# A graph attention and four transformer layers on one core: the first slab in two halves, b2 added later, the last head pair written out, and the last attention by token and destination blocks

## Chip, cores and metric

One core of one Trainium2 chip. The metric is the device time of one execution in microseconds (us), as the median of several runs; lower is better.

## What is computed

256 nodes (tokens) of 768 features pass two stages, each with a residual sum around it.

```
h   = layernorm(x)
h   = elu(gat(h, W1, a_src1, a_dst1, b1))     # 8 heads of 768, 8192 edges
x1  = x + gat(h, W2, a_src2, a_dst2, b2)      # 1 head of 768
out = x1 + ffn(layernorm(x1))                 # 4 layers: 12-head attention, ReLU FFN, in layers 1 and 3 a mixture of 8 experts
```

`gat` projects the nodes (`h @ W`), forms a score per edge, `leaky_relu(alpha_s[src] + alpha_d[dst])`, takes a softmax over the edges that end in one node, and sums the source nodes' features with these weights.

## The kernel before

**Precision.** Weights and activations are split into a high and a low part; a product is three matmuls (high by high, high by low, low by high). ACT copies the high part (`w_hi`, L392), DVE subtracts to get the low one (`w_lo`, L694; activations at L718, L720, L823).

**Weights** come in slabs of 128 x 2304 through a ring of four buffers (`raw`, `w_hi`, `w_lo`). SP issues the loads in order (L309 to L324): x in two blocks, the identity, slabs 0 to 3, and each later slab once the low part of the slab that had its buffer is done. `split` on ACT waits for the load and for the buffer to be used up; `split` on DVE waits for ACT's.

**The order of the work** is written out by hand, one instruction stream per engine, with semaphores between them. An engine that waits holds up everything behind it in its stream.

**Start.** ACT's queue issues `idx_i` (sources), `idx_i` (destinations) and `iota`, the latter spread to 128 partitions (L381 to L383). DVE takes statistics of x, POOL raises the variance to the power of -1/2 (`power`, L347), meanwhile DVE casts indices and iota (`index_pairs`, L848), then normalises x (L741). PE turns it, ACT and DVE split it, and DVE compares indices with the iota (`one_hots`, L855, 16 tables) of which PE counts the edges of each pair of nodes (`count_edges`, L1305, in between the first projections). A matmul of 32 rows (L1296) expands the relative position bias.

**Heads.** `features` projects x with W1 of a head in four groups (two column halves by two token blocks, 18 matmuls each), `alphas` on DVE forms both dot products per node (L753, L759), ACT spreads the source sums (`row_spread`, L423), PE turns them into a row (`source_row`, L1239), DVE adds, takes the leaky ReLU and the maximum (`graph_max`, L769 to L781), ACT exponentiates (L430), DVE weights by the edge counts and divides (`graph_norm`, L793 to L806), PE turns the weights (`turn_weights`, L1246), ACT copies them, PE aggregates (`aggregate`, L1262). The ELU runs in three parts over ACT and DVE (`elu_all`, L443, L812, L448, L818, L452, L823). `second_features` multiplies with the rows of W2 that belong to the head and adds up in banks 0 to 3. Two heads run per turn of a loop, in DVE's and ACT's streams three turns; PE's last pairs are written out. Head i's ELU and W2 run beside head i+2's projection. Before the loop DVE adds b2 to the residual (L893).

**Last graph attention** (head number GH). When banks 0 to 3 hold the projection, ACT copies the four groups (L417), and the same steps as in a head follow, undivided: the weights aren't divided by their sum, this is done with the sum into x1 (L921). PE runs filler matmuls (`keep_busy`, L1175) while it waits. Each group is added to the residual and taken into the statistics (L924), POOL's `power(2)` follows, DVE normalises into `res` (L741), and the first dense layer begins (first matmul at 306.9 us).

**Dense layers.** Two pairs of layers in a loop; nothing of it is touched but the filler count in front of it (15).

## Time and profile before

| | us |
|---|---|
| median of 3 runs (719.34 to 720.0) | 719.83 |
| the profiled execution, its own time | 716.37 |
| its span, first to last instruction | 714.7 |
| PE busy | 674.9 (94%) |
| DVE busy | 500.3 (70%) |
| ACT busy | 396.9 (56%) |
| mean granted clock of TensorE | 0.992 |

Span and rows come from the profiled execution, 3.46 us faster than the median. In a timeline each line is start, duration, engine, line of the kernel, operation, output <- input; in brackets the idle time of the engine before it and what ended that. PE is the matmul, PEld its weight load, POOL is GpSimd, SP the engine that issues most loads. A busy PE counts filler too.

### The profile page before, as it was taken

The numbers are of one execution on the slowest core, as the hardware profiler recorded it, in microseconds if no ns is written. First come the engines' busy times: TensorE is split into PE (matmuls) and PEld (weight loads), VectorE is DVE, ScalarE is ACT, GpSimd is POOL, SyncE is SP. The second block draws the span as 40 slices with busy tenths as digits, with TensorE's granted clock in tenths as the row PEclk, the third lists the DMA queues.
The fourth block names the chain that finished last, engine by engine and source line by source line (L and its number), as shares of the span: only waits on it lengthen the run. The fifth ranks groups of instructions, "written<-read, shape, count | busy, mean of one in ns | idle before, by whom it ended". The sixth has DMA issues, their size and how long they took to land.

```text
span 714.7 us, 12482 instructions
## 1 busy us (share of the span) xinstructions
PE 674.9 (94%) x4388; PEld 619.7 (87%) x4388; DVE 500.3 (70%) x1188; ACT 396.9 (56%) x715; POOL 15.6 (2%) x29
## 2 busy tenths in 40 slices
PE   7998999999999899999998999999799989999994
PEld 5998999999999889788887988899798878888894
DVE  6978859678685965588735886377487538864585
ACT  4343654747456365177536666476465547655663
POOL 1000000000000000010000000000000000000000
PEclk9999999999999999999999999999999999999998
DMA  8834345373544714073331433216253404452121
GB/s 306 290 113 177 133 177 215 132 265 113 200 143 166 255 66 188 0 270 118 133 133 41 168 144 133 83 68 219 79 188 125 158 2 140 148 196 83 31 103 45
DMA packets 15644, 102.72 MB, mean 144 GB/s; under 512 B 2548, under 2 KB 2848, under 8 KB 6112
## 3 DMA queue, kind: packets, MB, share of 16 engines
q1 hardware_dynamic: 12400, 91.35, 35.8%
q0 software_dynamic: 1936, 9.86, 3.5%
q10 hardware_dynamic: 1248, 0.74, 0.5%
q8 instruction: 35, 0.57, 0.3%
q14 instruction: 25, 0.20, 0.1%
HBM read 101.13 MB, written 0.81 MB: 143 GB/s over the span
## 4 chain that ended last, share of the span: by engine, by line
issue 66%; PE 25%; DVE 5%; ACT 2%; POOL 1%; DMA 1%; ACTq 0%; DVEq 0%; POOLq 0%
PE bank L1168 6%; PE bank L1170 6%; PE bank L1169 6%; PE bank L1262 3%; PE bank L1305 2%; DVE w_lo L694 1%; DMA iota<-in_iota 1%; POOL rs_out L347 1%; DVE prod L753 1%; DVE elu L855 0%; ACT elu L443 0%; ACT elu L448 0%; PE bank L1246 0%; DVE elu L812 0%; ACT w_hi L392 0%
## 5 line engine op out<-in xcount | busy, mean ns | idle before, releaser
L392 ACT ACTIVATE w_hi<-raw 128x2304 fp32r<-128x2304 f32 (+2 forms) x82 | 161.5, 1990 | 14.4 <-PE bank L1170 13.2
L694 DVE TENSOR_TENSOR w_lo<-raw,w_hi 128x2304 fp32r<-128x2304 f32 (+3 forms) x61 | 142.2, 2333 | 20.6 <-ACT w_hi L392 19.9
L1168 PE MATMUL bank<-act_hi,w_hi 128*128 128x256 f32 (+2 forms) x384 | 115.0, 300 | 7.1 <-DVE act_lo L720 5.0
L1168 PE MATMUL bank<-w_hi,hid_hi 128*128 128x384 f32 (+1 forms) x328 | 112.9, 344 | 2.8 <-DVE hid_lo L1130 2.3
L1168 PE MATMUL bank<-w_hi,act_hi 128*128 128x384 f32 x312 | 108.9, 349 | 3.2 <-ACT h_nat L417 1.4
L1170 PE MATMUL bank<-act_hi,w_lo 128*128 128x256 f32 (+2 forms) x384 | 108.8, 283 | 2.2 <-issue 2.2
L1170 PE MATMUL bank<-w_hi,hid_lo 128*128 128x384 f32 (+1 forms) x328 | 110.0, 335 | 0.0
L1169 PE MATMUL bank<-w_lo,hid_hi 128*128 128x384 f32 (+1 forms) x328 | 109.8, 335 | 0.0
L1169 PE MATMUL bank<-act_lo,w_hi 128*128 128x256 f32 (+2 forms) x384 | 108.6, 283 | 0.0
L1170 PE MATMUL bank<-w_hi,act_lo 128*128 128x384 f32 x312 | 105.1, 337 | 0.0
L1169 PE MATMUL bank<-w_lo,act_hi 128*128 128x384 f32 x312 | 105.1, 337 | 0.0
L1168 PEld LDWEIGHTS bank<-act_hi,w_hi 128*128 128x128 f32 (+2 forms) x384 | 72.9, 190 | 18.6 <-DVE act_lo L720 9.5
L1170 PEld LDWEIGHTS bank<-act_hi,w_lo 128*128 128x128 f32 (+2 forms) x384 | 73.0, 190 | 2.4 <-issue 2.4
L1169 PEld LDWEIGHTS bank<-act_lo,w_hi 128*128 128x128 f32 (+2 forms) x384 | 73.1, 190 | 0.0
L568 ACT ACTIVATE prob<-prob,nmax 128x256 f32<-128x256 f32 x96 | 47.7, 498 | 42.0 <-DVE nmax L948 42.0
L1168 PEld LDWEIGHTS bank<-w_hi,hid_hi 128*128 128x128 f32 (+1 forms) x328 | 61.6, 188 | 5.5 <-DVE hid_lo L1130 3.0
L1168 PEld LDWEIGHTS bank<-w_hi,act_hi 128*128 128x128 f32 x312 | 59.0, 189 | 8.3 <-issue 4.0
L1169 PEld LDWEIGHTS bank<-w_lo,hid_hi 128*128 128x128 f32 (+1 forms) x328 | 61.7, 188 | 0.0
L1170 PEld LDWEIGHTS bank<-w_hi,hid_lo 128*128 128x128 f32 (+1 forms) x328 | 61.6, 188 | 0.0
L1169 PEld LDWEIGHTS bank<-w_lo,act_hi 128*128 128x128 f32 x312 | 59.2, 190 | 0.2
L1170 PEld LDWEIGHTS bank<-w_hi,act_lo 128*128 128x128 f32 x312 | 59.1, 189 | 0.0
L706 DVE TENSOR_TENSOR w_lo<-raw,w_hi 128x1152 fp32r<-128x1152 f32 x40 | 54.1, 1351 | 1.0
(146 smaller groups left out, 938.9 us busy)
## 6 DMA issues: line engine op xcount, KB each, us to landing
raw<-in_slabs SPq DMA_DIRECT2D x74, 1152.0 KB, 5.2
av<-in_avec POOLq DMA_DIRECT2D x8, 768.0 KB, 4.4
bias<-dist_dram POOLq DMA_DIRECT2D x1, 2304.0 KB, 9.9
raw<-in_slabs SPq DMA_DIRECT2D x6, 288.0 KB, 2.9
res<-in_x SPq DMA_DIRECT2D x2, 384.0 KB, 3.6
av<-in_a POOLq DMA_DIRECT2D x1, 768.0 KB, 4.5
out<-v_nat SPq DMA_DIRECT2D x2, 384.0 KB, 2.4
raw<-in_slabs SPq DMA_DIRECT2D x2, 312.0 KB, 3.1
```

The costliest lines, as they stand in the source:

```text
L347: nc.gpsimd.tensor_tensor(rs_out[:, :], rs_in[:, :], minus_half[:, :], ALU.pow)\
L392: nc.scalar.activation(w_hi[0:rows, r, 0:n], raw[0:rows, r, 0:n], ACT.Copy)\
L568: nc.scalar.activation(prob[:, b, qb, :], prob[:, b, qb, :], ACT.Exp, scale=-1.0, bias=nmax[:, b, qb:qb + 1], accum_out=psums[:, b, qb:qb ...
L694: nc.vector.tensor_tensor(w_lo[0:rows, r, 0:n], raw[0:rows, r, 0:n], w_hi[0:rows, r, 0:n].bitcast(F32), ALU.subtract)\
L706: ins = nc.vector.tensor_tensor(w_lo[:, r, at], raw[:, r, at], w_hi[:, r, at].bitcast(F32), ALU.subtract)
L753: ins = nc.vector.tensor_tensor_reduce(out=prod[:, 2 * v + tok, :], in0=h_nat[:, buf, tok, cols(half)], in1=av[:, v, cols(half)], scale=1. ...
L1168: nc.tensor.matmul(to, a_hi, b_hi, start=start, stop=False)
L1169: nc.tensor.matmul(to, a_hi, b_lo, start=False, stop=False)
L1170: return nc.tensor.matmul(to, a_lo, b_hi, start=False, stop=stop)
L1262: last = nc.tensor.matmul(halves(banks[p])[:, c, :], h_nat[:, buf, s, (2 * p + c) * P:(2 * p + c + 1) * P], gpT[:, buf, s, :], start=s == ...
L1305: last = nc.tensor.matmul(bank[2 + b][:, 0:N], onehot[n % 4][:, k, b * P:(b + 1) * P, 1], onehot[n % 4][:, k, :, 0], start=False, stop=False)
```

## The change

Four edits go together.

1. **Start.** The iota's load goes first on ACT's queue. Slab 0 is loaded and split in two halves with semaphores of their own, and the first group's first three chunks wait for the first half alone. Two one-hot tables, not three, go ahead of it on DVE; the distance matmul moves behind the first group, and two count blocks instead of one stand before the second group. On ACT the split of slab 1 and the first copy go ahead of the distance copy.
2. **b2** is added behind the last ELU and the split of slab 32, not before the head loop.
3. **The last head pair** is written out on DVE. For head 7 both halves of the dot products precede the split of slab 28, and the split of slab 29 stands between the maximum and the weights. `graph_norm` of head 7 then precedes the whole ELU of head 6.
4. **Last graph attention.** The groups of the last projection run in the order 0, 2, 1, 3 (both halves of token block 0 first). DVE takes dot products block by block, the last group from PSUM, writes the broadcast source sums itself, and PE turns the first block's row before the last group. Scores, maxima, exponentials, weights, turns and copies run by destination block, and so do the aggregation, the statistics and the power on POOL. ACT copies the last group only after DVE's sums. Filler counts change from 9, 17, 2, 15 to 5, 13, 1, 13.

```diff
-            for r in range(RING):
+            sp.dma_start(raw[:, 0, 0:SLAB // 2], slabs[0, :, 0:SLAB // 2]).then_inc(first_loaded, 16)
+            sp.dma_start(raw[:, 0, SLAB // 2:], slabs[0, :, SLAB // 2:]).then_inc(raw_loaded[0], 16)
+            for r in range(1, RING):
...
-            power(2)
+            pool.wait_ge(var0_ready, 1)
+            nc.gpsimd.tensor_tensor(rs_out[:, 0:1], rs_in[:, 0:1], minus_half[:, 0:1], ALU.pow)\
+                .then_inc(rstd0_ready, 1)
+            pool.wait_ge(rs_ready, 2)
...
+            act.dma_start(iota[:, :], iota_in.partition_broadcast(P)).then_inc(idx_loaded, 16)
             act.dma_start(idx_i[:, 0, :], src.rearrange("(p c) -> p c", p=P)).then_inc(idx_loaded, 16)
             act.dma_start(idx_i[:, 1, :], dst.rearrange("(p c) -> p c", p=P)).then_inc(idx_loaded, 16)
-            act.dma_start(iota[:, :], iota_in.partition_broadcast(P)).then_inc(idx_loaded, 16)
...
-            for g in range(4):
+            for g in (0, 2, 1, 3):
+                if g == 3:
+                    act.wait_ge(alpha_ready, GH + 2)
                 h_copy(GH, g, GNN_SLABS - 2, 0, g)
-            row_spread(GH)
-            graph_exp(GH)
-            graph_pT(GH, 0)
+            for b in range(NB):
+                act.wait_ge(gmax_ready, GH + 1 + b)
+                nc.scalar.activation(z_sb[:, b, :], e_sb[:, b, :], ACT.Exp, scale=-1.0,
+                                     bias=gmax[:, b:b + 1]).then_inc(gexp_ready, 1)
...
             layernorm(res, h_nat[:, 0], 1, nx_ready, index_pairs)
-            for n in range(3):
-                one_hots(n)
+            one_hots(0)
+            one_hots(1)
             act_low(0, 0)
-            split(0, 0)
+            dve.wait_ge(first_hi_ready, 1)
+            nc.vector.tensor_tensor(w_lo[:, 0, 0:SLAB // 2], raw[:, 0, 0:SLAB // 2],
+                                    w_hi[:, 0, 0:SLAB // 2].bitcast(F32), ALU.subtract).then_inc(first_lo_ready, 1)
             act_low(0, 1)
...
-            dve.wait_ge(small_loaded, 5 * 16)
-            for b in range(NB):
-                ins = nc.vector.tensor_tensor(res[:, b, :], res[:, b, :], b2_sb[:, :], ALU.add)
-            own.link(ins)
-            with own.loop(0, (GH - 2) // 2, 2 * (2 + 2 + 3)) as it:
+            def head_pair(it, last=False):
+
                 for u in range(2):
...
                     alphas(i + 2, u, 0)
-                    split(i * 4 + 8, 0)
-                    alphas(i + 2, u, 1)
-                    split(i * 4 + 9, 1)
+                    if last and u == 1:
+                        alphas(i + 2, u, 1)
+                        split(i * 4 + 8, 0)
...
             graph_max(GH - 1)
-            elu_all(GH - 2, between=lambda: graph_norm(GH - 1))
+            split(GNN_SLABS - 3, 1)
+            graph_norm(GH - 1)
+            elu_all(GH - 2)
...
+            for tok in range(NB):
+                for half in range(2):
+                    g = 2 * half + tok
+                    if g < 3:
+                        dve.wait_ge(h_ready, GH * 4 + (half + 2 * tok + 1))
+                        source = h_nat[:, 0, tok, cols(half)]
+                    else:
+                        dve.wait_ge(slab_used, GNN_SLABS)
+                        source = bank[g][:, 0:HALF]
+                    hold(g)
+                    for v in range(2):
+                        ins = nc.vector.tensor_tensor_reduce(
+                            out=prod[:, 2 * half + v, :], in0=source, in1=av[:, v, cols(half)],
...
+                        if half == 1 and v == 0:
+                            own.link(ins)
+                            nc.vector.tensor_scalar(srcrow[:, tok, :], apart[:, tok, 0:1].to_broadcast([P, P]),
+                                                    apart[:, tok, 1:2], None, ALU.add).then_inc(row_ready, 1)
...
-                for g in range(4):
+                for g in (0, 2, 1, 3) if last_head else range(4):
...
-            count_edges(0, 3)
-            features(0, 1, 0, groups=(0,), ready=lambda c: pe.wait_ge(act_lo_ready, c + 1))
-            count_edges(3, 4)
+            count_edges(0, 2)
+            pe.wait_ge(first_lo_ready, 1)
+            by_tokens(0, 0, act_hi, act_lo, bank[4][:, 0:HALF], chunks=range(3),
+                      ready=lambda c: pe.wait_ge(act_lo_ready, c + 1))
+            pe.wait_ge(lo_ready[0], 1)
+            by_tokens(0, 0, act_hi, act_lo, bank[4][:, 0:HALF], chunks=range(3, KC),
+                      ready=lambda c: pe.wait_ge(act_lo_ready, c + 1)).then_inc(h_part, 1)
+            pe.wait_ge(rel_loaded, 2 * 16)
+            nc.tensor.matmul(bank[0][0:H, 0:REL], rel_sb[:, :], buckets[:, :], start=True, stop=True)\
+                .then_inc(dist_full, 1)
+            count_edges(2, 4)
...
-            second_features(GH - 1, GH, 2, last_head=True, hi=act_hi, lo=act_lo)
-            keep_busy(9)
-            source_row(GH, wait_y=False)
-            keep_busy(17)
-            turn_weights(GH)
-            keep_busy(2)
-            pe.wait_ge(gpT_ready, GH + 1)
-            for g in range(4):
-                half, d = divmod(g, 2)
+            second_features(GH - 1, GH, 2, last_head=True, hi=act_hi, lo=act_lo,
+                            between=lambda: last_row(0))
+            keep_busy(5)
+            last_row(1)
+            keep_busy(13)
+            for d in range(NB):
+                pe.wait_ge(gp_ready, GH + 1 + d)
                 for s in range(NB):
-                    last = nc.tensor.matmul(bank[g][:, 0:HALF], gpT[:, 0, s, d * P:(d + 1) * P],
-                                            h_nat[:, 0, s, cols(half)], start=s == 0, stop=s == NB - 1)
-                last.then_inc(agg2_full, 1)
+                    last = nc.tensor.transpose(halves(4 + d)[:, s, 0:P],
+                                               e_sb[:, d, s * P:(s + 1) * P], ident[:, :])
+                last.then_inc(gpT_full, 1)
+            keep_busy(1)
...
```

## Rows read from the trace of the kernel before

**Rows 1.** Busy by stretch: us, PE, PEld, DVE, ACT, POOL, clock, DMA share, GB/s.

```profile
2.30:5.20 2.90, 2.90 (x15) 2.10 (x14) 1.02 (x2) 1.28 (x1) 0.00 (x0) 1.00 0.83 297
5.30:7.25 1.95, 1.95 (x15) 1.55 (x14) 1.45 (x5) 0.00 (x0) 0.28 (x1) 1.00 0.51 136
68.20:71.50 3.30, 3.30 (x13) 3.30 (x12) 2.12 (x4) 2.38 (x5) 0.00 (x0) 0.55 0.05 22
73.50:243.90 170.40, 170.40 (x964) 166.62 (x964) 130.29 (x284) 97.81 (x130) 2.64 (x5) 1.00 0.49 176
243.90:287.60 43.70, 39.90 (x219) 37.93 (x219) 28.57 (x61) 23.20 (x35) 0.53 (x1) 1.00 0.41 154
245.80:249.20 3.40, 3.40 (x21) 3.40 (x22) 3.37 (x4) 0.00 (x0) 0.28 (x1) 1.00 1.01 416
```

**Rows 2.** Transfers: engine, number, KB each, median us to landing.

```profile
res<-in_x SPq DMA_DIRECT2D x2, 384.0 KB, 3.6
...
iota<-in_iota ACTq DMA_DIRECT2D x1, 128.0 KB, 6.7
```

**Rows 3.** Timeline of the start, POOL, DVE and PE.

```profile
6.96 0.69 POOL L347 TENSOR_TENSOR rs_out<-rs_in,minus_half 128x2 f32<-128x2 f32 x1 [5.53 <-DVE rs_in L735]
...
8.54 0.23 DVE L848 CAST idx_b<-idx_i 128x128 bf16<-128x128 int32 x1 [1.73 <-DMA iota<-in_iota]
...
9.14 1.65 DVE L741 TENSOR_SCALAR h_nat<-res,mv,rs_out 128x384 f32<-128x384 f32 x4
...
10.71 3.49 DVE L855 TENSOR_TENSOR elu<-iota_b,idx_b 128x2048 bf16<-128x2048 bf16 x3
...
15.11 2.55 DVE L694 TENSOR_TENSOR w_lo<-raw,w_hi 128x2304 fp32r<-128x2304 f32 x1
...
12.66 1.02 PE L1296 MATMUL bank<-buckets,rel_sb 32*12 32x511 f32 x2 [0.94 <-DMA buckets<-in_buckets]
...
20.95 1.09 PE L1305 MATMUL bank<-x 128*128 128x256 bf16 x8
```

**Rows 4.** Timeline of the first head's ELU, DVE and PE.

```profile
63.02 1.82 DVE L893 TENSOR_TENSOR res<-res,b_sb 128x768 f32<-128x768 f32 x2
...
65.08 0.43 DVE L812 TENSOR_SCALAR elu<-elu 128x512 f32<-128x512 f32 x1 [0.24 <-DVE res L893]
...
66.95 0.44 PE L1239 MATMUL bank<-ident,srcrow 128*128 128x128 f32 x2 [1.91 <-ACT elu L443]
...
73.49 0.44 PE L1168 MATMUL bank<-w_hi,act_hi 128*128 128x384 f32 x1 [1.40 <-ACT h_nat L417]
```

**Rows 5.** Timeline of the last two heads, PE, DVE and ACT.

```profile
245.76 0.44 PE L1239 MATMUL bank<-ident,srcrow 128*128 128x128 f32 x2 [1.81 <-ACT srcrow L423]
...
254.18 0.66 PE L1246 MATMUL bank<-ident,e_sb 128*128 128x128 f32 x4 [1.40 <-DVE e_sb L806]
...
251.96 0.43 DVE L812 TENSOR_SCALAR elu<-elu 128x512 f32<-128x512 f32 x1 [1.88 <-ACT elu L443]
...
276.18 0.69 DVE L823 TENSOR_TENSOR act_lo<-elu,act_hi 128x512 fp32r<-128x512 f32 x1 [0.70 <-ACT act_hi L452]
...
278.20 2.56 DVE L694 TENSOR_TENSOR w_lo<-raw,w_hi 128x2304 fp32r<-128x2304 f32 x1 [1.32 <-ACT w_hi L392]
...
255.89 0.62 ACT L452 ACTIVATE hid_hi<-elu 128x512 fp32r<-128x512 f32 x1
```

**Rows 6.** Timeline of the last graph attention, ACT, DVE and PE.

```profile
287.66 0.49 ACT L417 ACTIVATE h_nat<-bank 128x384 f32<-128x384 f32 x1 [2.63 <-PE bank L1170]
...
290.41 0.88 DVE L769 TENSOR_SCALAR z_sb<-bank,alpha 128x256 f32<-128x256 f32 x2 [0.98 <-PE bank L1239]
...
292.86 0.91 ACT L430 ACTIVATE z_sb<-e_sb,gmax 128x256 f32<-128x256 f32 x2 [2.98 <-DVE gmax L781]
...
295.98 5.43 PE L1358 MATMUL bank<-h_nat,gpT 128*128 128x384 f32 x16 [0.24 <-ACT gpT L435]
...
297.66 0.62 DVE L921 SCALAR_TENSOR_TENSOR x<-bank,grec,res 128x384 f32<-128x384 f32 x1 [2.68 <-PE bank L1358]
```

More of the change, by code:

```diff
@@ L503, in _ @@
             act_high(0, 0)
-            split(0, 0, first=True)
+            act.wait_ge(first_loaded, 16)
+            nc.scalar.activation(w_hi[:, 0, 0:SLAB // 2], raw[:, 0, 0:SLAB // 2], ACT.Copy).then_inc(first_hi_ready, 1)
             act_high(0, 1)
+            act.wait_ge(raw_loaded[0], 16)
+            nc.scalar.activation(w_hi[:, 0, SLAB // 2:], raw[:, 0, SLAB // 2:], ACT.Copy).then_inc(hi_ready, 1)
+            split(0, 1, first=True)
+            h_copy(0, 0, 0, 0, 4)
             act.wait_ge(dist_full, 1)
             nc.scalar.activation(dist[:, :], bank[0][0:H, 0:REL], ACT.Copy).then_inc(dist_ready, 1)
-            split(0, 1, first=True)
-            h_copy(0, 0, 0, 0, 4)
             split(0, 2, first=True)
@@ L903, in _ @@
                     alphas(i + 2, u, 0)
-                    split(i * 4 + 8, 0)
-                    alphas(i + 2, u, 1)
-                    split(i * 4 + 9, 1)
+                    if last and u == 1:
+                        alphas(i + 2, u, 1)
+                        split(i * 4 + 8, 0)
+                    else:
+                        split(i * 4 + 8, 0)
+                        alphas(i + 2, u, 1)
+                        split(i * 4 + 9, 1)
+            with own.loop(0, GH // 2 - 2, 2 * (2 + 2 + 3)) as it:
+                head_pair(it)
+            head_pair(GH // 2 - 2, last=True)
             graph_max(GH - 1)
-            elu_all(GH - 2, between=lambda: graph_norm(GH - 1))
+            split(GNN_SLABS - 3, 1)
+            graph_norm(GH - 1)
+            elu_all(GH - 2)
             split(GNN_SLABS - 2, 2)
@@ new lines, in _ @@
+            dve.wait_ge(row_full, GH + 1)
+            dve.wait_ge(gpT_full, GH)
+            for b in range(NB):
+                dve.wait_ge(alpha_ready, GH + 1 + b)
+                own.link(nc.vector.tensor_scalar(z_sb[:, b, :], bank[7][:, 0:N], alpha[:, 1, b:b + 1], None, ALU.add))
+                own.link(nc.vector.scalar_tensor_tensor(e_sb[:, b, :], z_sb[:, b, :], 0.2, z_sb[:, b, :],
+                                                        ALU.mult, ALU.max))
+                hold(H)
+                nc.vector.tensor_tensor_reduce(
+                    out=e_sb[:, b, :], in0=e_sb[:, b, :], in1=mask[:, b, :], scale=-1.0, scalar=BIG,
+                    op0=ALU.add, op1=ALU.min, accum_out=gmax[:, b:b + 1]).then_inc(gmax_ready, 1)
@@ new lines, in _ @@
+            for b in range(NB):
+                dve.wait_ge(gexp_ready, GH * 2 + (b + 1))
+                nc.vector.tensor_tensor_reduce(
+                    out=e_sb[:, b, :], in0=z_sb[:, b, :], in1=count[:, b, :], scale=1.0, scalar=0.0,
+                    op0=ALU.mult, op1=ALU.add, accum_out=gsum[:, b:b + 1]).then_inc(gp_ready, 1)
+            dve.wait_ge(gp_ready, GH + NB)
+            own.link(nc.vector.tensor_scalar(gsum[:, :], gsum[:, :], 1e-16, None, ALU.add))
+            own.link(nc.vector.reciprocal(grec[:, :], gsum[:, :]))
@@ new lines, in _ @@
+            for tok in range(NB):
+                for half in range(2):
+                    dve.wait_ge(agg2_full, 2 * tok + (half + 1))
+                    own.link(nc.vector.scalar_tensor_tensor(x1[:, tok, cols(half)], bank[2 * half + tok][:, 0:HALF],
+                                                            grec[:, tok:tok + 1], res[:, tok, cols(half)],
+                                                            ALU.mult, ALU.add))
+                    ins = nc.vector.bn_stats(stats[:, tok, half, :], x1[:, tok, cols(half)])
+                own.link(ins)
+                own.link(nc.vector.bn_aggr(mv[:, tok, :], stats[:, tok, :, :]))
+                nc.vector.tensor_scalar(rs_in[:, tok:tok + 1], mv[:, tok, 1:2], 1e-5, None, ALU.add)\
+                    .then_inc(rs_ready if tok else var0_ready, 1)
@@ L926, in _ @@
-            layernorm(x1, res, 2, res_ready)
+                if half == 0:
+                    dve.wait_ge(rstd_ready if tok else rstd0_ready, 2 if tok else 1)
+                nc.vector.tensor_scalar(res[:, tok, cols(half)], x1[:, tok, cols(half)], mv[:, tok, 0:1],
+                                        rs_out[:, tok:tok + 1], ALU.subtract, ALU.mult).then_inc(res_ready, 1)
             def rms_start(m):
@@ L1294, in _ @@
                 turn_half(0, half, h_nat[:, 0])
-            pe.wait_ge(rel_loaded, 2 * 16)
-            nc.tensor.matmul(bank[0][0:H, 0:REL], rel_sb[:, :], buckets[:, :], start=True, stop=True)\
-                .then_inc(dist_full, 1)
             def count_edges(first, end):
@@ L1407, in row_of_rms @@
                 last.then_inc(row2_full, 1)
-            keep_busy(15)
+            keep_busy(13)
             turn_tokens(1, 0)
```

62 lines of the change are left out of this document (43 added, 19 removed).

## Prediction

> **What bounds the kernel now.** I read the stretches first. From 73.5 to 243.9 us TensorE is busy for all of its 170.4 us at full clock, so in the repeated heads no other engine sets the pace, and a shift of TensorE at 73.5 comes out unchanged at 243.9. Ahead of it and behind it TensorE waits: it is busy 39.90 of 43.7 us at the end of the heads [rows 1], and in the last graph attention it runs filler between single steps of a chain over three engines. The four edits lie in exactly these places, so each is priced by the wait it touches, and the sum over the waits is the shift of everything behind 306.9, where nothing is edited but the filler count.
>
> Then I read the transfers of the start [rows 2] and, in order of time, what each engine waited for: at the start [rows 3], where the loop over the heads begins [rows 4], where it ends [rows 5], and in the last attention [rows 6].
>
> **The start.** DVE stood idle 1.73 us, to 8.54, for the iota, whose transfer is the last of three on ACT's queue and takes 6.7 us; the reciprocal root that the layer norm needs was there at 6.96 + 0.69 = 7.65 [rows 2, 3]. So the normalised x begins at N = 9.14 and could begin at 7.7, were the indices and the iota in by 7.0. But the iota now goes ahead of everything on that queue and flies beside x, which also sets N. How much x loses to it, no row shows directly. Bounds: nothing (N = 7.7), or 2 us (N = 9.7), because in the 1.95 us when the iota was the main thing in flight the engines moved 136 GB/s instead of 297 [rows 1], so little else got through. I take the middle of 7.7 and 9.14, N = 8.4, as the index loads behind the iota are small and x is only partly beside it. The Trainium skill ("DMA: Bandwidth & Descriptors", section on queues, rings and completion order) says that each DMA engine takes turns between the queues that have work, packet by packet; by it alone x would give up turns for every iota packet, and the sum would be that of the second rival below.
>
> From N the edits are arithmetic. New, on DVE: 1.57 to the first one-hot table (10.71 - 9.14), two tables of 3.49 / 3 each, three low parts of x of 0.95 (14.2 to 15.11), half of the 2.55 us split, three low parts, half a split: N + 8.35. The second half of the first matmul group, half of the 3.2 us from 17.7 to 20.95, ends at N + 9.95; then the distance matmul (1.02), formerly in the idle time before, and two count blocks of 1.09, where one stood before: the second group starts at N + 13.15. Before: 20.95 + 1.09 = 22.04, N + 12.9 [rows 3]. So the rearrangement itself costs 0.25 and N gives 0.75: **-0.5**, between -1.2 (N = 7.7) and +0.8 (N = 9.7). SP issues one load more ahead of slabs 1 to 3; DVE reaches slab 1 only after N + 12, so that is covered.
>
> **b2.** The two adds of b2, 1.82 us, stood on DVE just before the first head's ELU minimum, whose input was ready: minimum at 65.08 instead of 63.02. TensorE waited 1.91 for the ELU behind it, then 1.40 for the copy behind the whole ELU chain [rows 4]. The chain moves forward by 65.08 - 63.02 = 2.06. But TensorE's first wait vanishes and is not gone: it reaches the second one 1.9 us earlier, and there waits some 3.0 us in one piece (the group behind the first wait takes 3.2 at full clock, like the one from 17.7 to 20.95, and ends near 68.4 instead of 73.49 - 1.40 = 72.1; the copy comes at 73.49 - 2.06 = 71.43). After the wait of 1.91 the granted clock was 0.55 from 68.2 to 71.5, that is mostly 1.2 GHz, and that slow stretch cost nothing, because the copy was awaited anyway; after the wait of 1.81 at 245.76 it stayed 1.00 [rows 1, 5]. A wait of 3.0 is beyond both, so I expect the slow stretch again, now in dense work: (1 - 0.55) x 3.3 = 1.5 us lost. **-0.55**, between -2.06 (full clock) and -0.3. At its new place, after the last slab split and before the last dot products, the add delays the first token's source row (below).
>
> **The last pair of heads.** Written out, it puts the dot products of head 7 ahead of the split of slab 28 (2.55, as at the start [rows 3]). Its scores come 2.5 us earlier, so the 1.81 wait at 245.76 is gone. The split of slab 29 now fills the time of the exponentials, and the weights follow at once, where DVE had idled 1.88 and done a minimum (0.43): 2.3 us earlier. TensorE comes 1.8 earlier and waits 0.9 instead of 1.40 [rows 5]. What counts behind it is the ELU chain, since TensorE then waits for the last low part of head 7 at 276.18. In the new order the first minimum of head 6 comes no sooner (the weights, some 1.8 from 252.39 to TensorE's 254.18, are ahead of it), but the weights no longer stand between first and second minimum; I follow ACT: exponential, bias, copy of the weights and exponential in one run from 251.9, and the high part starts near 254.6 instead of 255.89, the third part follows 1.45 earlier, and so do both slab splits and the whole of head 7. **-1.45**, between -0.9 (only ACT's gain up to the second phase is kept) and -2.3 (all of the gain of the weights).
>
> **The last attention.** Before: the last group's copy at 287.66, scores at 290.41, aggregation at 295.98, first result on DVE at 297.66 [rows 6]. New:
> - Ahead of the last group stands the first token's row. The last low part of head 7 ends at 276.87 - 1.45 = 275.4; DVE's split of slab 32 follows 1.3 later [rows 5] and ends at 279.3, b2 at 281.1, and three products of at most 0.62 and the row itself, some 0.2, at 283.1. TensorE, with a third of a group (1.1) and two groups of 3.2 behind that low part, less 0.1, is there at 282.8: 0.3 of waiting, and 0.1 to 0.2 for the transposes: +0.4.
> - Behind the last group DVE reads PSUM itself. Product, row, second product, sum: 0.62 (the 384 wide PSUM form of 297.66 as bound) + 0.3 + 0.62 + 0.2 = 1.75, against 2.75 by copy, products, spread and transposes: -1.0.
> - By destination block the scores, 2.45 for both before (290.41 to 292.86), take two runs of 1.3 on DVE; behind them lie the first block's weighting (0.44, as one of the two sums at 290.41), two transposes (0.44, as at 245.76) and half a copy (0.45, an estimate from 0.49 for 384 columns), while the exponentials run beside: aggregation 3.95 after the scores instead of 5.57: -1.65.
> - Behind: DVE paces the four blocks as before (0.62 and the statistics each), gains two small operations (+0.4) and takes the first block's power off the path (0.69 [rows 3] less what the second block's still costs): -0.15.
>
> **-2.4**, between -1.4 (1 us of links and semaphores that I don't see) and -3.0 (no wait for the row). ACT's last copy now waits for the sums; behind it are the exponentials, which need the scores, later still.
>
> **Sum.** -0.5 - 0.55 - 1.45 - 2.4 = -4.9. The profiled execution took 716.37 us, so it would take 711.5. The median of the runs stands 3.46 above it, 719.83, and the same shift gives **714.9**.
>
> **The rivals.**
> - *Full clock at the head of the loop.* The 3.1 us wait isn't followed by a slow stretch. For it: 1.81 was not [rows 1, 5]. Against: 1.91 was. -6.4, 713.4.
> - *The iota holds up x.* N = 9.7 and the start loses 0.8. For it: the 136 GB/s [rows 1]. Against: x lands in 3.6 us beside the index loads [rows 2], without crowding. -3.6, 716.2.
> - *The last attention isn't shorter.* The first token's row comes late, because b2 and three products stand before it: 1.8 more in front of the last group. For it: 0.3 is a thin margin over three engines. -3.1, 716.7. This is also the case in which splitting by tokens does not do what it says.
> - *Slower.* The clock: filler falls from 15 to 13 and from 17 to 13, and new waits stand before the two halves of the first group, at the loop, before the last group and before the aggregation. If the clock halves behind all five, 5 x 1.5 = 7.5 is lost against 6.4 that the waits give: +1.1, 720.9; with slow stretches at their full 3.3 / 2 = 1.65 each, +1.9, 721.7. It decides from four and a half such places on; only the loop's wait is over 1.9, so it is unlikely.
>
> **How the numbers follow.** Forecast 0.48, full clock 0.22, x held up 0.15, last attention not shorter 0.11, slower 0.04. What two measurements of this kernel can tell apart is about 0.2%, 1.4 us. Every case but the last is faster by more than that; together, the second and third rival can eat the gain to 1.8 us and with a bound more fall below it, for which I set 0.07; slower by over 0.2% 0.03; faster 0.90. The range runs from 712.6 (full clock and a bit of the lower bounds) to 717.4 (rivals two and three and their bounds in part).
>
> **What would show it.** Start: DVE's index cast without its 1.73 wait, h_nat at 8.4, second group of matmuls near 21.5. Loop: no wait for the ELU at the row of head 1, one wait of 3 us for the copy, then a clock near 0.55. End of heads: no wait for the spread row of head 7, the last low part about 1.45 earlier against the loop's end. Last attention: 2.0 from the last group to the scores, 3.9 to the aggregation. Wrong would be: x landing later than before, a wait of over 1 us before the last group, or an end of the heads that stays where it was.

## The result, and the profile after

| | before | after |
|---|---|---|
| median of the runs | 719.66 us (4 runs, 719.34 to 720.0) | 708.93 us (4 runs, 706.71 to 710.53) |
| profiled execution, its span | 716.37, 714.7 | 708.9, 707.2 |

The ratio is 0.9863, with a 95% interval of 0.9834 to 0.9892: 10.7 us less, where 4.9 were forecast, and below the range (712.6). The two profiled executions differ by 7.5 us only; part of the rest is explained below.

First, where the profiles part. Each line is one instruction of TensorE, found in both timelines; the last column is the sum of everything ahead of it.

| start of | before | after | difference |
|---|---|---|---|
| source row of head 0 | 45.75 | 47.17 | +1.42 |
| weights of head 1, turned | 86.09 | 86.92 | +0.83 |
| weights of head 6, turned | 240.23 | 241.05 | +0.82 |
| first transposes of the dense layers | 305.33 | 301.50 | -3.83 |
| last transposes ahead of the second turn of the dense loop | 499.20 | 495.39 | -3.81 |
| next transposes but one, for the feed-forward part | 580.23 | 572.83 | -7.40 |
| last transposes | 701.03 | 693.62 | -7.41 |

So the edited part gave 3.83 in these two profiles, and 3.6 came at one place between 499 and 580 us, in code that the change does not touch.

**The start.** Transfers of the kernel after:

```profile
res<-in_x SPq DMA_DIRECT2D x2, 384.0 KB, 5.8
...
iota<-in_iota ACTq DMA_DIRECT2D x1, 128.0 KB, 5.5
```

Its timeline at the start, POOL, DVE and PE:

```profile
9.23 0.87 POOL L354 TENSOR_TENSOR rs_out<-rs_in,minus_half 128x2 f32<-128x2 f32 x1 [7.79 <-DVE rs_in L757]
...
8.99 0.22 DVE L861 CAST idx_b<-idx_i 128x128 bf16<-128x128 int32 x1
...
10.22 1.65 DVE L763 TENSOR_SCALAR h_nat<-res,mv,rs_out 128x384 f32<-128x384 f32 x4 [0.67 <-POOL rs_out L354]
...
11.23 2.79 PE L1281 MATMUL bank<-ident,h_nat 128*128 128x128 f32 x12 [3.65 <-DVE h_nat L763]
...
23.20 0.43 PE L1244 MATMUL bank<-w_hi,act_hi 128*128 128x384 f32 x1
```

The iota came 1.2 earlier than in [rows 2], but x landed at 5.8 instead of 3.6. The index cast has lost its wait of 1.73 [rows 3]; the reciprocal root now comes last, and the normalised x begins at 10.22 instead of 9.14. The second group starts at 23.20, 12.98 behind it (forecast 13.15). In the trace of before its first matmul starts at 21.79, 12.65 behind the normalised x; the 22.04 of the prediction is where the count block ahead of it ends, and the two overlap. So the second group comes 1.41 later.

The old start is itself no fixed number. In the nine profiles with the old order of loads and the old start, the normalised x begins between 8.24 and 10.88, each time behind the wait of DVE's cast for the iota; [rows 3] shows one of these, 9.14. In the five profiles with the iota first and ACT's queue otherwise as changed it begins between 10.22 and 10.48, each time behind the reciprocal root.

**The head of the loop, the last heads and the last attention**, timeline of the kernel after:

```profile
66.31 0.44 PE L1315 MATMUL bank<-ident,srcrow 128*128 128x128 f32 x2
...
72.90 0.69 PE L1244 MATMUL bank<-w_hi,act_hi 128*128 128x384 f32 x1 [3.01 <-ACT h_nat L429]
...
244.62 0.38 PE L1315 MATMUL bank<-ident,srcrow 128*128 128x128 f32 x2
...
252.60 0.66 PE L1331 MATMUL bank<-ident,e_sb 128*128 128x128 f32 x4 [1.02 <-DVE e_sb L819]
...
275.46 0.69 DVE L836 TENSOR_TENSOR act_lo<-elu,act_hi 128x512 fp32r<-128x512 f32 x1 [0.70 <-ACT act_hi L464]
...
283.72 0.33 PE L1323 MATMUL bank<-ident,srcrow 128*128 128x128 f32 x1
...
287.02 1.28 PE L1251 MATMUL bank<-ident 128*128 128x128 f32 x10
...
288.74 0.48 DVE L970 TENSOR_SCALAR z_sb<-bank,alpha 128x256 f32<-128x256 f32 x1
...
293.04 3.39 PE L1454 MATMUL bank<-h_nat,gpT 128*128 128x384 f32 x10
...
294.62 0.62 DVE L989 SCALAR_TENSOR_TENSOR x<-bank,grec,res 128x384 f32<-128x384 f32 x1 [1.73 <-PE bank L1454]
...
297.56 0.58 POOL L372 TENSOR_TENSOR rs_out<-rs_in,minus_half 128x1 f32<-128x1 f32 x1 [53.20 <-DVE rs_in L995]
...
301.50 0.88 PE L1281 MATMUL bank<-ident,res 128*128 128x128 f32 x6 [0.24 <-DVE res L1001]
```

Against [rows 4]: no wait at the row of head 1, and one of 3.01 for the copy. Against [rows 5]: the row of head 7 waits for nothing, the weights for 1.02 instead of 1.40, and the last low part comes at 275.46 instead of 276.18, which is 1.55 earlier against the +0.83 of the loop. Against [rows 6]: the filler behind the last group starts at 287.02 (287.46 before), the scores at 288.74 (290.41), the aggregation at 293.04 (295.98).

**The second turn of the dense loop.** Before:

```profile
505.24 0.38 PE L1168 MATMUL bank<-act_hi,w_hi 128*128 128x256 f32 x1 [1.53 <-issue]
...
508.31 0.58 PE L1170 MATMUL bank<-act_hi,w_lo 128*128 128x256 f32 x1 [2.22 <-issue]
...
507.15 1.28 ACT L474 ACT_TABLE_LOAD   x1 [5.59 <-issue]
```

After:

```profile
501.60 0.38 PE L1244 MATMUL bank<-act_hi,w_hi 128*128 128x256 f32 x1 [1.72 <-issue]
...
500.99 1.28 ACT L486 ACT_TABLE_LOAD   x1 [3.08 <-issue]
```

TensorE's clock there (stretch, PE's busy time, granted clock, DMA share, GB/s), before, then after:

```profile
508.40:511.80 3.40, 3.40 (x17) 0.54 0.02 5
```

```profile
501.60:505.10 3.50, 3.50 (x28) 1.00 0.03 7
```

"issue" means a wait for nothing that the profile shows: no semaphore, no transfer of data. Both engines have just jumped back to the first instruction of their loop. Before, TensorE waited 1.53, ran five matmuls, waited 2.22 in the middle of a product of three, and ran 3.4 us at a granted clock of 0.54, mostly 1.2 GHz; ACT began 5.59 after its last instruction. After, TensorE waits once, 1.72, the clock stays at 1.00, and ACT waits 3.08. The matmuls of that stretch are the same in both kernels.

### The profile page after: what moved, and what is told of

It is laid out like the page before. It is cut to its first block, busy times and chain, and to the rows that moved or that the text cites. A ratio compares the mean times of both kernels' runs of the same rounds, so it can differ in the third digit from the quotient of the medians.

```text
span 707.2 us, 12404 instructions
## 1 busy us (share of the span) xinstructions
PE 671.2 (95%) x4366; PEld 616.3 (87%) x4366; DVE 501.0 (71%) x1195; ACT 396.8 (56%) x716; POOL 16.5 (2%) x30
## 4 chain that ended last, share of the span: by engine, by line
issue 59%; PE 26%; DVE 9%; ACT 4%; POOL 1%; DMA 1%; ACTq 0%; SPq 0%; POOLq 0%; DVEq 0%
PE bank L1244 7%; PE bank L1246 6%; PE bank L1245 6%; PE bank L1347 3%; DVE w_lo L716 2%; PE bank L1386 2%; ACT elu L460 1%; ACT w_hi L404 1%; DMA res<-in_x 1%; ACT elu L455 1%; POOL rs_out L354 1%; DVE elu L825 1%; DVE prod L775 1%; DVE elu L831 0%; DVE elu L868 0%
## 5 line engine op out<-in xcount | busy, mean ns | idle before, releaser
L404 ACT ACTIVATE w_hi<-raw 128x2304 fp32r<-128x2304 f32 (+1 forms) x81 | 159.4, 1988 | 13.1 <-PE bank L1246 13.1
L716 DVE TENSOR_TENSOR w_lo<-raw,w_hi 128x2304 fp32r<-128x2304 f32 (+3 forms) x60 | 139.7, 2329 | 20.4 <-ACT w_hi L404 19.8
```

The source lines that it names most:

```text
L404: nc.scalar.activation(w_hi[0:rows, r, 0:n], raw[0:rows, r, 0:n], ACT.Copy)\
L716: nc.vector.tensor_tensor(w_lo[0:rows, r, 0:n], raw[0:rows, r, 0:n], w_hi[0:rows, r, 0:n].bitcast(F32), ALU.subtract)\
```

## The experiments

Two theories of the part that was not forecast. *Place*: instructions are fetched in blocks; the jump makes both engines wait for a block, and an engine waits again where that block ends soon behind the jump. The change altered the length of the programs ahead of the loop. The page of the kernel before lists packets of instructions on two queues (number, MB, share of the span):

```profile
q8 instruction: 35, 0.57, 0.3%
q14 instruction: 25, 0.20, 0.1%
```

That is 16 KB a packet on the first and 8 KB on the second. *Timing*: the wait hangs on when the jump comes, or on the traffic then. All ratios are to the kernel before, run beside each.

**Each part alone, on the kernel before.** The start's edits:

> The kernel before with the edits of the start alone (first slab in two halves, iota first on ACT's queue, distance matmul behind the first group). Theory: the iota ahead of the indices holds up x, so x lands at 5.8 us instead of 3.6, the normalised x begins near 10.2 instead of 9.1, and the second group of matmuls starts near 23.2 instead of 21.8: the start alone costs 1.4 at the end of the counts, and, as TensorE waits again at 66 us for the ELU chain (1.91 before), which hangs on the same start, it stays 1.0 to 1.5 us longer through the heads. Rival: the later start is covered by the waits at 66 and 73 us, since DVE's chain there hangs on slabs and not on x: no change at 86 us. For the wait of 2.22 us for nothing that the profile shows inside the dense loop: the theory of position (where TensorE's program stands, here one instruction later) keeps it, the theory of timing lets it come and go.

Measured: 720.2 us, ratio 1.0015 (0.9999 to 1.0031). The start alone does not help. In its profile x is waited for until 6.46 and the normalised x begins at 10.31; the wait at the jump:

```profile
510.95 0.38 PE L1183 MATMUL bank<-act_hi,w_hi 128*128 128x256 f32 x1 [2.94 <-issue]
...
513.84 0.37 PE L1184 MATMUL bank<-act_lo,w_hi 128*128 128x256 f32 x1 [1.87 <-issue]
```

The second wait stays, after four matmuls instead of five: one more wait instruction stands in TensorE's program ahead of the loop.

The last pair of heads, by moving DVE's code alone:

> The kernel before with the last pair of heads written out on DVE alone; TensorE's program is unchanged. Theory: 1.55 less to the last group of the heads, as in the changed kernel, nothing lost behind it: 1.4 to 1.7 faster up to 490 us. The two waits of TensorE at the second turn of the dense loop (1.53 and 2.22 without a releaser) stay, if they hang on where its program stands; the whole is then 1.5 faster. If they hang on when the turn comes against the slab loads, the second may vanish and the whole is up to 5 faster.

Measured: 717.15, ratio 0.9977 (0.9962 to 0.9991), 1.7 us. TensorE jumps 2.2 sooner than in the profile of before (501.47 instead of 503.71; 0.65 of it was there at head 0's weights already), with both waits, the second again after five matmuls:

```profile
504.43 0.58 PE L1179 MATMUL bank<-act_hi,w_hi 128*128 128x256 f32 x1 [2.96 <-issue]
...
507.60 0.58 PE L1181 MATMUL bank<-act_hi,w_lo 128*128 128x256 f32 x1 [1.73 <-issue]
...
507.22 1.28 ACT L474 ACT_TABLE_LOAD   x1 [7.89 <-issue]
```

The first wait is 2.96 here, and 2.94 and 3.00 in the two other profiles of this series with both waits, against 1.53 in the profile shown of before; and the clock behind it was 0.51 over 6.8 us, not 0.54 over 3.4. So that profile had a cheap jump. From the last transposes ahead of the second turn to the first ones of the feed-forward part (499.20 to 580.23 in the table above) it took 81.0 us, these three take 82.6 to 82.7: 1.6 to 1.7 us, half of what it lies below the median of its runs (3.3). Where the other half lies, no run shows.

The adds of b2:

> The kernel before with the two adds of b2 moved behind the heads alone; TensorE's program is unchanged. Theory: the chain at the loop's head moves 2.06 forward, TensorE waits some 3.0 us in one piece for the copy, its clock then stands near 0.55 for 3.4 us, and 0.6 are left of the 2.06 from 86 us on. Behind the heads the adds cost 0.9 to 1.8 on DVE before the last dot products, where the order of before has no spare time: the last attention starts later by that and the whole is 0.3 to 1.2 slower up to 490 us. Rival: the adds fall into a wait of DVE there, and the whole is 0.6 faster.

Measured: 718.05, ratio 0.9988 (0.9968 to 1.0007): no difference that can be told. Its wait of 2.97 was followed by a clock of 0.50 to 0.59 for 6.8 us.

The last attention:

> The kernel before with the last graph attention by token and destination blocks alone, fillers 5, 13 and 1 instead of 9, 17 and 2 in it, and 15 kept ahead of the dense loop; b2 stays at its old place. TensorE's program ahead of the dense loop is 8 instructions shorter. Theory: 3.1 less between the last group of the heads and the first dense matmul, a little more than in the changed kernel, since b2 no longer stands on DVE before the first token's row (up to 0.1). Position theory for the 2.22 wait: it goes, as in the changed kernel (9 instructions shorter), and the whole is 3.1 + 3.6 = 6.7 faster. Rival: it stays, and the whole is 3.1 faster.

Measured: 710.09, ratio 0.9882 (0.9858 to 0.9906), 8.5 us. In its profile TensorE waits once at the jump, 1.30, then 0.21 after 21 matmuls, and ACT 3.19; the same stretch takes 77.2 us. The four ratios add up to -1.38%, the whole change to -1.37%. The four intervals together leave some 0.4% open, so this shows no more than that the parts touch each other little; the part that shortens TensorE's program brought the surplus.

The three other parts keep TensorE's second wait after four or five matmuls, though their jumps come between 501.5 and 508.0 us. When the jump comes does not move this wait.

**Fillers alone.** To tell place from timing, nine warm-up matmuls more in the first ten us, on the kernel before and on the changed one:

```diff
-            for _ in range(40):
+            for _ in range(49):
                 nc.tensor.matmul(bank[1][:, 0:N], zeros[:, 0:P], zeros[:, 0:N], start=True, stop=True)
```

> The kernel before with 49 instead of 40 warm-up matmuls at the very start, in a time in which TensorE waits anyway (1.58 us before the first transposes); everything behind them stands 9 matmuls later in TensorE's program. Position theory: the 16 KB block of TensorE's instructions in which the dense loop begins ended 5 matmuls behind the loop's first instruction in the kernel before; now it ends just ahead of it. So only the wait at the jump back (1.3 to 3.0 us) is left, the one 5 matmuls later (2.22 in the profile shown, 1.66 to 1.87 in three others) and the slow clock behind it are gone, and the kernel is 3.5 to 5.5 us faster by fillers alone, near 715. Rival: the second wait hangs on when the jump comes, or on what the loop loads, and the time stays within 1 us of before.

Measured: 716.13, ratio 0.9957 (0.9941 to 0.9972), 3.1 us. The second wait is gone, but the first is 3.21, and the clock falls behind it (0.51 from 508.8 to 512.2). The stretch from the last transposes to the next but one takes 81.1 us, 1.6 less than in the three profiles above; the rest of the gain isn't located.

> The changed kernel with 49 instead of 40 warm-up matmuls, in the 3.65 us in which TensorE waits for the normalised x; TensorE's program ahead of the dense loop is then as long as in the kernel before. Position theory: the second wait without a releaser comes back some 5 matmuls behind the jump, with a slow clock behind it: 3.5 to 5.5 slower than the changed kernel, near 713. Rival (the wait went because the last attention or the phase of the loads changed): no change, 708 to 709, or up to 0.5 faster because the start's clock stays full.

Measured: 709.9, ratio 0.987 (0.9852 to 0.9887): within the interval of the changed kernel. The second wait is back, short, and not where I expected it:

```profile
499.53 0.38 PE L1244 MATMUL bank<-act_hi,w_hi 128*128 128x256 f32 x1 [1.13 <-issue]
...
502.60 0.38 PE L1245 MATMUL bank<-act_lo,w_hi 128*128 128x256 f32 x1 [0.95 <-issue]
```

It comes after 16 matmuls (nine, six transposes, one). The expectation had counted wrongly. A filler of the last attention is two matmuls in the trace (keep_busy(5) is the row at 287.02 with x10), so the 11 fillers fewer of the change, of 32 bits, move the place by 22, the nine warm-up matmuls, of 16 bits, by 9. Counted so, the block's end should lie 5 matmuls behind the jump in the kernel before, 5 + 22 = 27 in the changed one less a little for one more wait instruction, 18 with nine more, and 5 + 18 = 23 with the last attention alone. Seen: 5, no wait, 16, 21. Where it lies far enough off, the next block has come by then: in the kernel after a packet of 16 KB lands at 503.20, and no wait follows.

**The jump taken away.** TensorE's dense loop written out in Python (the other engines keep theirs):

```diff
-            with pe.Fori(0, L // 2) as it:
+            for it in range(L // 2):
```

> The changed kernel with TensorE's dense loop of two turns written out, so that its program has no jump back there; the other engines keep their loops. Theory: the wait at the jump back (1.72 in the changed kernel's profile, up to 3.0 in others) goes, since the instructions behind the last one of the first turn are then the next in line: 1.5 to 3.0 faster, near 706.5. Rival: fetching in line stalls at every block end as well, or ACT and DVE wait for their own instructions at their jump and hold up TensorE: no change or slower.

Measured: 706.63, ratio 0.9836 (0.9819 to 0.9853), 1.9 us below the changed kernel's ratio, though the intervals overlap. No wait above 0.3 us for "issue" is left near 500 us.

> The kernel before with TensorE's dense loop written out: no jump back, so neither of the two waits there. Theory: 2.9 to 3.2 for the first wait, 1.7 to 2.2 for the second, and half of a slow stretch of 3.4 to 6.8 us behind them, together 5.5 to 8 less than before's usual 719.3: 712 to 714. Then the four edits alone are worth this time less that of the changed kernel with the same loop written out (706.6): 5.5 to 7. Rival: a good part of the jump's cost is ACT's or DVE's own jump, and the time stays above 715.

Measured: 717.65, ratio 0.999 (0.9969 to 1.0011). The expectation falls, the rival holds. Its profile:

```profile
509.52 1.28 ACT L474 ACT_TABLE_LOAD   x1 [5.78 <-issue]
...
512.51 0.39 PE L1168 MATMUL bank<-act_hi,w_hi 128*128 128x256 f32 x1 [2.76 <-DVE act_lo L720]
```

TensorE now runs on and waits 2.76 for the low part of x, and its clock falls behind that (0.51 from 514.3 to 517.7). The low part waits for the reciprocal root, that for the last sum of squares, which is ACT's first instruction behind *its* jump, 5.78 after its last one. In the kernel before, this wait lay beside TensorE's own. So two engines have to come out of the jump early.

**ACT's place.** Six tiny copies at ACT's start, in idle time, move its loop by six instructions:

```diff
+            act.wait_ge(pool_const, 1)
+            for k in range(6):
+                nc.scalar.activation(spread[:, 0, 4 * k:4 * k + 4], zeros[:, 0:4], ACT.Copy)
```

> The kernel before with TensorE's dense loop written out and six tiny ACT copies of zeros at the very start, in ACT's idle time, so that ACT's dense loop begins six instructions later in its program. Position theory for ACT: the first block of instructions behind ACT's jump no longer ends right behind its first instruction, ACT waits 3.1 us at the jump instead of 5.8, TensorE's wait of 2.76 for the low part of x behind it goes, with its slow clock: 712 to 714 instead of 717.65. Rival (the load of the queues, or timing): ACT still waits 5 us or more, and the time stays at 717 to 718.

Measured: 712.14, ratio 0.9914 (0.989 to 0.9937). ACT behind the jump:

```profile
503.46 1.28 ACT L477 ACT_TABLE_LOAD   x1 [2.45 <-issue]
```

2.45 instead of 5.78, no wait for the low part, full clock: 5.5 us by the two ratios from six copies of zeros, 4.2 by the two profiles' stretch at the jump (80.2 and 76.1). In the three runs with the copies ACT waits 2.30 to 3.22, in the six others that keep the last attention of before 4.93 to 8.16. So place holds for ACT too, as far as these runs go: no other number of copies was tried. With the loops kept:

> The kernel before with nothing but 9 more warm-up matmuls and the same six ACT copies: both programs are moved, no loop is written out. Position theory: TensorE has one wait at its jump (1.1 to 1.7 as in the changed kernel, now that ACT's two fetches no longer go beside it), ACT 3.1, full clock behind: 713.5 to 715.5, that is 4 to 5.5 less than before from fillers alone. Rival: as with the 9 matmuls alone, 716.1.

Measured: 717.22, ratio 0.9979 (0.9959 to 0.9998): missed. ACT waits 3.22, TensorE 3.29 at a clock of 0.60 behind it. Nine matmuls more take the end of the block out of the first instructions behind the jump, and the first wait is long all the same (3.21 in the run with nine alone). So I put the end farther behind the jump instead, with nine fewer (31 in place of 40):

> The kernel before with 31 instead of 40 warm-up matmuls and the six ACT copies of zeros at the start: TensorE's program ahead of the dense loop is within two instructions as long as in the changed kernel, ACT's dense loop no longer begins behind a block's end, no loop is written out, and the rest is as before. Position theory: at the jump TensorE waits once, 1.1 to 1.7, ACT 3.1, the clock behind stays full: 713.5 to 715, that is 4 to 5.5 less than before. Rival (the place alone does not set it; what the edits changed in time does): 717 or more, with a wait of 3 us.

(That the program is then as long as in the changed kernel is the same miscount.) Measured: 713.49, ratio 0.9938 (0.9915 to 0.9961), 4.5 us less, from fillers alone and nothing else; how much of it is TensorE's place and how much ACT's isn't told apart. Its profile:

```profile
506.83 0.38 PE L1171 MATMUL bank<-act_hi,w_hi 128*128 128x256 f32 x1 [1.34 <-issue]
...
509.90 0.44 PE L1208 MATMUL bank<-ident,res 128*128 128x128 f32 x2 [1.30 <-issue]
...
505.62 1.28 ACT L477 ACT_TABLE_LOAD   x1 [2.30 <-issue]
```

By the count the block ends 5 + 9 = 14 matmuls behind the jump; the second wait is seen after 13. Both waits are short, and the clock is 1.00 behind them.

**What the packets show.** The trace gives a time to each packet of instructions, so the fetch can be seen and not only inferred. The stretch in the table is the one from the last transposes ahead of the second turn to the first ones of the feed-forward part.

| kernel, one profile each | 16 KB packets ahead of the loop's first instruction | TensorE's first wait | stretch |
|---|---|---|---|
| before | 1 | 1.53 | 81.0 |
| before with b2, the heads or the start alone | 2 | 2.94 to 3.00 | 82.6 to 82.7 |
| before with nine more, without and with the copies | 2 | 3.21, 3.29 | 81.1, 80.4 |
| before with nine fewer and the copies | 1 | 1.34 | 78.4 |
| before with the last attention alone | 1 | 1.30 | 77.2 |
| changed, twice, with nine more, with the iota last | 1 | 1.13 to 1.72 | 76.8 to 77.9 |
| TensorE's loop written out: before, before with the copies, changed | 0 | none | 80.2, 76.1, 76.3 |

Each first wait ends 1.5 to 2.1 us behind the landing of the last of these packets, and each second wait of 0.2 us or more 1.3 to 1.5 behind the landing of one further packet. In the kernel before they land at 503.69 and 507.02, and TensorE goes on at 505.24 and 508.31. Written out, none starts in the 15 us ahead of the second turn, and there is no such wait. This settles the fetch for TensorE, and it bounds the theory of place: the second wait stands where the count puts it, but the first one is long where two packets come at once. TensorE's program is the same in the kernel before, in b2 alone and in the heads alone; in the first profile there was one packet, in the others two. What decides that is open.

**Better versions.** The order of ACT's loads put back in the changed kernel:

> The changed kernel with the order of the loads on ACT's queue as it was (indices first, iota last). Theory: x lands near 3.6 us again, the normalised x begins at 9.1 (held up there by the iota) and not 10.2, the second group of matmuls starts near 22.3 instead of 23.2, and the first source row comes 1 us earlier: 1.0 to 2.0 faster at 86 us and at the end, 707 to 708. Rival: the iota's later arrival costs the one-hot tables as much as x gains, no change.

Measured: 706.96, ratio 0.9838 (0.9821 to 0.9855), which overlaps with the changed kernel's interval. x lands at 3.6 and the normalised x begins at 8.76:

```profile
8.16 0.23 DVE L861 CAST idx_b<-idx_i 128x128 bf16<-128x128 int32 x1 [1.37 <-DMA iota<-in_iota]
...
8.76 1.65 DVE L763 TENSOR_SCALAR h_nat<-res,mv,rs_out 128x384 f32<-128x384 f32 x4
```

> The changed kernel with the dense loop of TensorE written out and the order of ACT's loads as it was before. Theory: the two gains, 2.3 and 2.0, lie in different places and add up: 704.5. Rival: what the earlier start gives is lost in the loop's head, where TensorE's wait of 3.0 us is set by the chain of DVE and ACT; then 706.5.

Measured: 706.75, ratio 0.9835 (0.981 to 0.9861): the two gains did not add up. Its profile against that of the changed kernel with the loop written out shows where it went: the first matmuls behind the copy at the head of the loop over the heads start at 71.19 instead of 73.13, 1.94 earlier, but the granted clock behind that wait is 0.75 from 69.5 to 76.4, where it was 1.00, and at the weights of head 1 only 0.37 is left (85.36 and 85.73). Whether this was so in the other runs too isn't known.

> The changed kernel with the dense loop of TensorE written out and the iota as the third load of SP's queue, behind both halves of x and ahead of the identity, the indices on ACT's queue. Theory: x lands near 3.6 us, as nothing large flies beside it, and the iota is there by 6.5 instead of 8.5, so the normalised x begins near 7.9 instead of 9.1: 1 us less than with the iota last on ACT's queue, near 703.5. Rival: the identity, pushed back behind the iota, or the slabs, now set the first transposes: no gain over the iota last, or slower.

Measured: 705.9, ratio 0.9823 (0.9797 to 0.9849), the lowest with the last one below, though the intervals overlap. The iota landed only after 6.6, so the normalised x began at 8.99, no sooner than with the iota last.

> The same as the one with the iota on SP's queue, and TensorE's loop over the heads written out as well, with 24 matmuls of zeros added to a bank that holds zeros in the 3.0 us in which TensorE waits for the copy at the first head. Theory of the b2 term (the wait is followed by a slow clock): no slow stretch behind it in any run, so 0 to 3 less, in the mean 1.0 to 1.7, and a narrower spread. Rival: the slow stretch comes as seldom without fillers, or it is hidden behind the next copy, and there is no change.

Measured: 705.92, ratio 0.9815 (0.9789 to 0.984). The wait of 2.96 is filled, nothing is won: the profile without fillers had no slow stretch behind that wait either.

> The changed kernel once more, for its spread: 708.9 in four runs so far. Theory: the second wait of TensorE stays away and ACT's stays near 3.1, the median lies within 1 us of 708.9. Rival: a part of the runs has the waits of before, and the median lies above 710.5.

Measured: 708.61, ratio 0.9859 (0.9834 to 0.9884).

## Why the prediction was wrong, and where it was right

**The step that failed** is the one that closes the first part, that the sum over the waits is the shift of everything behind 306.9, "where nothing is edited but the filler count". No instruction there is edited, but the filler count sets where the loop's first instruction stands. The runs show in its place that the jump costs the kernel before some 5 us more than the changed one.

Three ways to price the edits without it agree. With nothing but fillers the kernel before takes a ratio of 0.9938, the changed one 0.9863: the four edits are worth 0.75%, 5.4 us. With TensorE's loop written out and ACT moved it is 0.9914 against 0.9836, 5.6 us. Each has an uncertainty of some 2.5 us from its two intervals. And the last transposes ahead of the second turn start at 498.58 to 501.39 in six profiles (the kernel before, its fillers and its loop written out), in the mean 499.8, and at 493.91 to 495.39 in four of the changed kernel (twice, with nine more, with the loop written out), in the mean 494.4: 5.4 again; the two profiles at the top, 3.8, are one draw of this. The stretch at the jump takes 82.3 in the mean of the kernel before and its three parts with the second wait after four or five matmuls, and 77.2 in the two profiles of the changed kernel: 5.1. Together that is 10.5 of the 10.7.

So the forecast of 4.9 held for the edited part, in part by luck: in the two profiles at the top the start misses its term by 1.9 one way, the last attention by 0.7 the other way. In the trace of before the jump's rows stood open, 505.24 with 1.53 and 508.31 with 2.22 for "issue", and I did not read beyond the edited stretch.

The Trainium skill ("Runtime: NRT & Kernel Launch", section on instruction fetch mechanics) says that prefetch is sequential, and that a taken branch to a block that is not held must fetch it before it goes on; the waits of 1.1 to 3.3 us at the jump, with the packets ahead of their ends, agree. It calls the crossing into the next block mostly hidden; shortly behind a jump it was not, 2.22 here.

**The terms.** The sign was right (faster, 0.90). Of the rivals, that the iota holds up x came true, a full clock at the loop in some profiles; the last attention was shorter, and nothing was slower but the start.

- *Start*, -0.5: it is +1.42 at the first source row, beyond the upper bound of +0.8. The rival that the iota holds up x was the case. I had bounded x's loss at 2 us, to N = 9.7; the first statistics began 2.1 later (6.29 for 4.17), the second half of x came 0.24 later still, and the root took 0.87 for 0.69: 7.7 + 2.1 + 0.24 + 0.18 = 10.22. What I named against that rival, that x lands in 3.6 beside the index loads, weighed small loads like a large one. The rearrangement itself was right: N + 12.98 for N + 13.15, though it cost 0.33 and not 0.25, as the second group had stood at N + 12.65. N itself was read from one profile of a start that varies by 2.6 us. The Trainium skill ("DMA: Bandwidth & Descriptors", queues, rings and completion order) says that each DMA engine takes turns between the queues that have work, packet by packet; the 5.8 of x beside the iota, against 3.6, agrees with it.
- *b2*, -0.55: from head 0's turned weights to head 1's, 30.90 before (86.09 - 55.19), 30.32 after, -0.58, with the 3 us wait and a clock of 0.55 as forecast. But this is one of three outcomes. In the profiles with that wait and a full clock behind it the stretch takes 28.9 (56.65 to 85.55 with nine matmuls more, -2.0, the rival's price); in that of b2 alone, with 6.8 us of slow clock, 31.7 (54.34 to 86.04, +0.8).
- *Last pair of heads*, -1.45: -1.55 in the profile, -1.7 by itself in the runs, by the mechanism named.
- *Last attention*, -2.4: from the end of the heads to the first dense transposes -3.1 (-3.83 + 0.72). The first token's row cost 0.3 for 0.4 (of the 0.72 gained ahead of it, 287.46 - 287.02 = 0.44 are left behind it); from there to the scores 1.72 against 2.95, -1.2 for -1.0; scores to aggregation 4.30 against 5.57, -1.3 for -1.65; behind the aggregation -0.9 instead of -0.15 (8.46 to the first transposes, against 305.33 - 295.98 = 9.35). That last term was mis-sized: DVE's four blocks take as long as before, but the first block's statistics and root (297.56) are done beside them, and only one token's are left behind the last block.
- *The median as the profile plus 3.46*: the profile shown of before was a cheap execution of its jump, by 1.6 to 1.7 us. The runs of before lie between 714.8 and 722.2 over all jobs, those of the changed kernel between 706.7 and 710.5, and its profile is at their median.

## What to carry to other kernels

Look for "issue" waits at the jump back of a loop that is run a few times, on every engine on the path, and count how many instructions lie between the loop's first one and the next such wait: if it is a handful, moving the loop by a few idle instructions ahead of it, or writing it out, may be worth more than an edit of the work. A change in the number of instructions ahead of such a loop is an edit of the loop's time, and comparisons of two kernels should be repeated with the loop moved. And a large load issued ahead of others on one queue can delay what another queue carries.

## What was not expected of the hardware

The jump made TensorE wait 1.13 to 1.72 us where one packet of 16 KB came ahead of the loop's first instruction, and 2.94 to 3.29 where two came. A second wait of 1.66 to 2.22 followed where the next block began 4 or 5 matmuls behind the jump, of 0.95 to 1.30 where it began 13 to 16 behind, and of 0.21 at 21. Why the same program is met by one packet or by two is not explained. The clock does not follow from the length of a wait: behind the same wait of 3.0 us at the head of the loop over the heads it stayed full in five profiles and fell in five others. Two stretches with the same matmuls, with the last attention alone and in the kernel after:

```profile
72.66:76.10 3.44, 3.44 (x20) 1.00 0.00 0
```

```profile
72.90:76.30 3.40, 3.40 (x11) 0.55 0.00 0
```
